# Routing the third token group earlier in its last eight experts, with a second PSUM bank and the first expert slot pulled ahead

## The chip, the cores and the metric

The kernel runs on one core of a Trainium2 chip. The metric is the device time of one execution in microseconds (us). Five engines work side by side, each through its own instructions in order: TensorE (PE), VectorE (DVE), ScalarE (ACT), GpSimd (POOL) and SyncE (SP, which here only issues DMAs). They wait for one another through semaphores.

## The reference

Two decoder layers work on 2,048 tokens (32 sequences of 64) of width 128. Each of the six parts adds to the residual x what it computes from the layer-normalized x. What matters here is the end of the second layer:

```
x = x + linear_attention_causal(norm(x))
# dense experts: all 8 experts run on every token, and a gate weighs them
h = relu(norm(x) @ proj_in[e]);   x += sum_e gate[token, e] * (h @ proj_out[e])
# routed experts: 16 experts, the best 2 of each token, by softmax of logits
logits = norm(x) @ Wr + br;       top 2 -> weights w
y = (silu(xn @ W1[e]) * (xn @ W3[e])) @ W2[e]
x += w * (layernorm(y) * gamma[e] + beta[e])
```

## The kernel before, in words

The 2,048 tokens are 16 tiles of 128, X stays in SBUF, and four tiles make a group, so there are four groups. The stage called "layer" runs three things through each other: the causal attention (tile by tile), the dense experts (8 experts for each of 4 groups, n = 0 to 31) and the routing of finished groups. The stage "experts" then runs the routed experts in 47 slots of 128 rows. The order on each engine is written out by hand in `tensor_layer`, `vector_layer`, `scalar_layer`, `pool_layer`, and then `tensor_experts`, `vector_experts`, `scalar_experts`, `pool_experts`, `sync_experts`. The scheduler is that order alone.

A dense expert n is `ens_widen` (six matmuls into banks 0 and 1, lines 1290 to 1292), `ens_raise` (ReLU by ACT, line 1671), `ens_narrow` (sixteen matmuls into bank 2, line 1300) and `ens_stream` (four DVE instructions that add the gated result to X, line 1438). PE runs widen(n) and then narrow(n-1). Because there is one bank for narrow, narrow(n) waits until stream(n-1) has read it: `PE.wait_ge(e_streamed, G * n)`.

A group g is routed when all 8 dense experts have been added: `route_begin` (statistics, line 1447 on), `route_root` (POOL), `route_apply` (normalized rows, line 1462), `route_turn` (four PE transposes, line 1319), `route_move` and `route_copy` (ACT), `route_score` (logits on PE, line 1328), `route_choose` (best two of 16 on DVE, lines 1472 to 1488), `route_rank` (positions by two pairs of matmuls, lines 1334 and 1335), `route_place` (row numbers `row_at` on DVE, lines 1496 to 1507) and `route_send` (eight indirect DMAs from POOL that scatter the rows into a DRAM table sorted by expert, line 1749). Groups 0 and 1 are routed inside the dense experts of the groups after them. Group 2 is routed inside the last group's experts (n = 24 to 31), group 3 after all of them, inside the first slots. In the last group POOL sends group 1 (two DMAs for each of e = 0 to 3, but without a wait between them) and then group 2.

There is one table `row_at`, so `route_place(g)` waits until the sends of group g-1 have landed, by one count `rows_sent`. When group 2 is placed, `vector_slots` lists the first 9 slots on DVE (lines 1520 to 1562): slots that hold rows of the first three groups alone. SP's `slot_load(0)` waits for that list and for the sends of three groups, and loads 128 rows (line 1998).

A slot is `slot_turn` (PE transpose, line 1819), `slot_x_move` (ACT), `slot_widen` (four matmuls, lines 1826 and 1827), `slot_gate` (SiLU on ACT), `slot_product` (DVE, line 1910), `slot_turn_hidden` (four transposes, line 1836), `slot_hidden_move` (ACT), `slot_narrow` (eight matmuls, line 1844), the layer norm on DVE and POOL, and `slot_answer` (an indirect DMA, line 1972). Step m of the loop runs narrow(m-4), turn(m-1), turn_hidden(m-3), widen(m-2). At m = 2 PE runs `route_turn(3)` ahead of widen(0); ACT runs `route_move(3)` and `route_copy(3)` ahead of the hidden move and the gate of that step; DVE's `slot_product(0)` of m = 2 stands behind `route_apply(3)` of m = 1.

Of the kernel before, what the change touches and what calls it, by code (L numbers as in the profile page):

```python
# [32 lines left out]
G = 4  # L33
# [41 lines left out]
def build(nc, a, out):  # L75
# [4 lines left out]
    with ctx:  # L80
# [92 lines left out]
        row_at = sb("row_at", [P, K1, G], U32)  # L173
# [69 lines left out]
        z_step, z_raised, z_hid, z_logits = Tally(sem("zone_step")), sem("zone_raised"), sem("zone_hid"), sem("zone_logits")  # L243
# [20 lines left out]
        rows_sent, r_scored, r_raised, r_ranked, r_copied = (sem(n) for n in ("rows_sent", "r_scored", "r_raised", "r_ranked", "r_copied"))  # L264
# [698 lines left out]
        def tensor_zone_routes():  # L963
            PE.wait_ge(r_ld.sem, r_ld.n)
            PE.matmul(bank[6][0:R0, 0:B], rw1[:], pooled[:], start=True, stop=True).then_inc(z_hid, 1)
            PE.wait_ge(z_tanh, 1)
            PE.matmul(bank[7][0:B, 0:E0], rh[:], rw2[:], start=True, stop=True).then_inc(z_logits, 1)
# [12 lines left out]
            m.then_inc(z_listed, 1)  # L980
# [40 lines left out]
        def scalar_zones():  # L1021
            ends(ACTE, 2)
            ACTE.wait_ge(r_ld.sem, r_ld.n)
            ACTE.wait_ge(z_hid, 1)
# [13 lines left out]
        def vector_zone_routes():  # L1038
# [10 lines left out]
            DVE.wait_ge(z_logits, 1)  # L1049
# [123 lines left out]
        ups, narrows = banks[:, 0:2, :], bank[2]  # L1173
# [15 lines left out]
        def flat(m):  # L1189
            return m.rearrange("p t e -> p (t e)")  # L1190

# [102 lines left out]
        def ens_narrow(g, e, n):  # L1294
            PE.wait_ge(e_raised, CX * n + CX)
            if n > 0:
                PE.wait_ge(e_streamed, G * n)
            for j in range(G):
                for c in range(CX):
                    m = PE.matmul(narrows[:, j * P:(j + 1) * P], ghid[e % 2][:, c, j * P:(j + 1) * P], wpo[:, e, c, :],  # L1300
                                  start=(c == 0), stop=(c == CX - 1))
# [35 lines left out]
        def keep_busy():  # L1337

            for _ in range(2):
                PE.matmul(narrows[:, 0:P], ident, ident, start=True, stop=True)  # L1340

        def tensor_layer():
# [19 lines left out]
            for n in range(TURNS):  # L1362
# [68 lines left out]
        def ens_stream(g, e, n):  # L1431
# [4 lines left out]
            for j in range(G):  # L1436
                t = g * G + j
                DVE.scalar_tensor_tensor(out=X[:, t, :], in0=narrows[:, j * P:(j + 1) * P], scalar=gate[:, t, e:e + 1], in1=X[:, t, :],  # L1438
# [16 lines left out]
        def route_apply(g):  # L1455
            z = r_step
            if g > 1:
                DVE.wait_ge(rows_sent, (g - 1) * K1 * G * 16)
# [32 lines left out]
        def route_place(g):  # L1491
# [14 lines left out]
            z.on(DVE.tensor_copy(row_at[:], rk[:]))  # L1506
# [57 lines left out]
        def vector_layer():  # L1564
# [22 lines left out]
            for n in range(TURNS):  # L1587
# [3 lines left out]
                if n % 2 == 0:  # L1591
# [3 lines left out]
                    run(lambda n: norm_apply(n1, n), k)  # L1595
                    expert_at(n - 1, ens_stream)
                else:
                    run(causal_stream, k - 2)
                    run(ens_moments, k - 2)
                    if middle and e == 5 or last and e == 3:  # L1600
# [13 lines left out]
                if last and e == 5:  # L1614
# [66 lines left out]
        def route_copy(g):  # L1681
            ACTE.wait_ge(r_step.sem, r_at[g, "normed"])
            if g > 1:
                ACTE.wait_ge(rows_sent, (g - 1) * K1 * G * 16)
# [59 lines left out]
        def route_send(g, tiles=range(G)):  # L1744
            POOL.wait_ge(r_step.sem, r_at[g, "placed"] - 1)
            POOL.wait_ge(r_copied, g + 1)
            for t in tiles:
                for k in range(K1):
                    POOL.indirect_dma_start(a["routed_rows"], bass.IndirectOffsetOnAxis(ap=row_at[:, k, t:t + 1], axis=0),  # L1749
                                            rows[g % 2][:, t, k, :], None).then_inc(rows_sent, 16)  # L1750
# [22 lines left out]
        def pool_layer():  # L1773
# [8 lines left out]
            for n in range(TURNS):  # L1782
# [11 lines left out]
                if g == GROUPS - 1 and e == 5:  # L1794
# [52 lines left out]
        def tensor_experts():  # L1847
# [139 lines left out]
        def slot_load(n):  # L1987
# [3 lines left out]
            if n == 0:  # L1991
                SP.wait_ge(rows_sent, (GROUPS - 1) * K1 * G * 16)
            if n == WHOLE:
                SP.wait_ge(rows_sent, GROUPS * K1 * G * 16)
# [134 lines left out]
```

## Time and profile before

| what | value |
|---|---|
| device time, three runs | median 733.63 us (733.19 to 733.96) |
| the profiled execution | 731.71 us, of it 730.4 us between first and last instruction |
| mean granted TensorE clock | 0.95 of full speed |
| PE, DVE, ACT, POOL busy | 632.0, 449.3, 339.8, 285.9 us |
| share of the span | 87%, 62%, 47%, 39% |

The profile is one execution. Its instruction rows carry the start in microseconds from the first instruction, so one can lay the engines over each other. An engine's idle time before a row is printed in brackets, with what ended it. The dense experts run from about 373 to 538 us, the slots from 538 us, and the last answers are added from 720 us on. The change lies between 510 and 545 us.

### The profile page before, as it was taken

Reading aid. Unit: us, or ns where it says so; the run is one execution under the profiler, and the core shown is the slowest. Engines: PE = TensorE matmul, PEld = TensorE weight load, DVE = VectorE, ACT = ScalarE, POOL = GpSimd, SP = SyncE. Lnnn points to the kernel's source line nnn. Section 1 sums busy time; section 2 is a strip of 40 time slices with the busy share of each in tenths; the row PEclk is TensorE's granted clock in tenths of the full one; section 3 lists DMA queues with packets and bytes.
Section 4 is the critical chain, followed back from the end, with each engine's and each line's share of the span. In section 5 each row is a group of like instructions: output and inputs, shape, how many; then the busy total and the mean of one; then the engine's idle time right before and its main releaser. Section 6 shows DMA issues by size and latency. Waiting matters only on the chain.

```text
span 730.4 us, 20275 instructions
## 1 busy us (share of the span) xinstructions
PE 632.0 (87%) x6543; PEld 497.8 (68%) x6543; DVE 449.3 (62%) x1687; ACT 339.8 (47%) x814; POOL 285.9 (39%) x512
## 2 busy tenths in 40 slices
PE   5996998999559999995899999898967899999980
PEld 3665877777339999984678878687845566666660
DVE  5985899999334444434555667655646666666665
ACT  3643756666226666653445544343332244444440
POOL 3413565565332222214422222431524555555551
PEclk9997999999859999999999999999999799999995
DMA  7491000000099999907930000000111133232225
GB/s 206 80 331 32 20 21 21 18 17 18 1 165 154 171 172 142 136 1 200 372 122 1 2 2 2 16 16 3 41 42 59 56 85 83 81 88 81 81 74 180
DMA packets 86166, 61.96 MB, mean 85 GB/s; under 512 B 21056, under 2 KB 75968, under 8 KB 85936
## 3 DMA queue, kind: packets, MB, share of 16 engines
q1 hardware_dynamic: 81584, 54.01, 35.7%
q0 software_dynamic: 2528, 5.20, 2.0%
q10 hardware_dynamic: 1952, 1.45, 0.7%
q8 instruction: 57, 0.93, 0.6%
q14 instruction: 45, 0.37, 0.2%
HBM read 37.42 MB, written 23.22 MB: 83 GB/s over the span
## 4 chain that ended last, share of the span: by engine, by line
PE 51%; DVE 18%; issue 17%; POOL 8%; ACT 3%; DMA 2%; DVEq 1%; POOLq 0%; ACTq 0%; SPq 0%
PE banks L953 6%; PE banks L1826 5%; PE banks L1827 5%; PE banks L1844 5%; PE banks L1300 3%; PE banks L945 3%; PE banks L1836 3%; DVE top L755 3%; DVE pr L757 2%; DVE tot L767 2%; POOL rstd L313 2%; DVE h L320 2%; POOL routed_rows L1749 2%; PE banks L936 2%; PE banks L938 2%
## 5 line engine op out<-in xcount | busy, mean ns | idle before, releaser
L313 POOL TENSOR_TENSOR rstd<-ve,neghalf 128x1 f32<-128x1 f32 x80 | 45.1, 563 | 173.2 <-DVE ve L307 173.2
L1972 POOL DMA_INDIRECT answers<-yn,answer_at x47 | 49.2, 1048 | 65.7 <-DVE yn L1936 64.1
L1844 PEld LDWEIGHTS banks<-narrow_mem,ghid 128*128 128x128 f32 x376 | 50.0, 195 | 31.1 <-issue 31.1
L1300 PE MATMUL banks<-wpo,ghid 128*128 128x128 f32 x512 | 64.7, 279 | 2.6 <-DVE X L1438 2.6
L1105 DVE TENSOR_TENSOR YT<-YT,banks 128x64 f32 x104 | 23.0, 221 | 70.5 <-PE banks L961 63.0
L1910 DVE TENSOR_TENSOR ghid<-ghid,banks 128x512 f32<-128x512 f32 x47 | 32.3, 686 | 53.9 <-PE banks L1827 53.9
L1300 PEld LDWEIGHTS banks<-wpo,ghid 128*128 128x128 f32 x512 | 60.1, 192 | 5.6 <-issue 2.4
L1139 POOL CAST zx<-HT 128x128 fp32r x104 | 28.6, 300 | 86.5 <-PE banks L938 77.6
L1671 ACT ACTIVATE ghid<-banks 128x512 f32<-128x512 f32 x64 | 38.3, 598 | 51.9 <-PE banks L1292 48.5
L1844 PE MATMUL banks<-narrow_mem,ghid 128*128 x376 | 51.1, 280 | 8.5 <-DVE yn L1928 7.8
L320 DVE TENSOR_SCALAR h<-X,mv,rstd 128x128 f32<-128x128 f32 x80 | 40.4, 516 | 24.4 <-POOL rstd L313 23.5
L953 PE MATMUL banks<-narrow_mem,zhidT 128*128 x416 | 54.9, 275 | 0.0
L1438 DVE SCALAR_TENSOR_TENSOR X<-banks,gate,X 128x128 f32<-128x128 f32 x128 | 35.9, 343 | 26.0 <-PE banks L1300 26.0
L1826 PE MATMUL banks<-w,hT 128*128 x94 | 50.8, 623 | 0.0
L953 PEld LDWEIGHTS banks<-narrow_mem,zhidT 128*128 128x128 f32 x416 | 50.5, 192 | 0.0
L1013 ACT ACTIVATE zhidT<-banks 128x512 f32<-128x512 f32 x52 | 31.1, 597 | 41.9 <-PE banks L945 41.9
L1827 PE MATMUL banks<-w,hT 128*128 x94 | 49.2, 605 | 0.0
L1871 ACT ACTIVATE hT<-banks 128x128 f32<-128x128 f32 x47 | 13.1, 278 | 74.8 <-PE banks L1819 74.8
L327 PE MATMUL banks<-consts,h 128*128 128x128 f32 x80 | 23.6, 320 | 25.7 <-DVE h L320 22.5
L825 ACT ACTIVATE pr<-pr 128x512 f32<-128x512 f32 x32 | 20.2, 631 | 41.1 <-DVE pr L757 41.0
L717 PE MATMUL banks<-wvo,ov 64*64 64x128 f32 x1024 | 33.8, 280 | 6.2 <-ACT ov L840 5.1
L672 PE MATMUL banks<-hT,wqk 128*128 128x128 f32 x256 | 34.5, 291 | 5.1 <-ACT hT L332 5.0
(279 smaller groups left out, 1627.5 us busy)
## 6 DMA issues: line engine op xcount, KB each, us to landing
routed_rows<-pad_row SPq DMA_DIRECT2D x1, 16576.5 KB, 107.0
w<-in_L_ffn_W SPq DMA_DIRECT2D x2, 4096.0 KB, 27.0
gb<-in_gamma_beta SPq DMA_DIRECT2D x47, 128.0 KB, 3.0
xg<-routed_rows SPq DMA_DIRECT2D x47, 64.5 KB
narrow_mem<-in_L_ffn_Wa SPq DMA_DIRECT2D x1, 2048.0 KB, 12.2
wpi<-in_proj_inT SPq DMA_DIRECT2D x1, 1024.0 KB, 18.5
ctxT<-in_ctxT SPq DMA_DIRECT2D x32, 32.0 KB, 2.3
ctxd<-in_ctx SPq DMA_DIRECT2D x32, 32.0 KB, 2.2
```

The costliest lines, as they stand in the source:

```text
L313: POOL.tensor_tensor(z.rstd[n % 2][:], z.ve[n % 2][:], neghalf[:, 0:1], ALU.pow).then_inc(z.root, 1)
L320: DVE.tensor_scalar(z.h_of(n), X[:, n, :], z.mv[n % 2][:, 0:1], z.rstd[n % 2][:, 0:1], ALU.subtract, ALU.mult).then_inc(z.normed, 1)
L672: m = PE.matmul(bank[k][:, j * P:(j + 1) * P], wqk[:, 4 * k + j, :], hT[n % 2][:], start=True, stop=True)
L717: m = PE.matmul(out_sums[(b + g) % 2][b * S:(b + 1) * S, :], ov[n % 2][half, g, j, :], wvo[half, g, j, :], start=(j == 0), stop=(j == JX - 1))
L953: m = PE.matmul(bank[4 + n % 2][:, 0:D], zhidT[n % 2][:, c, :], narrow_mem[:, bass.ds(zone + (E0 * F0 + c * D), D)], start=(c == 0), stop= ...
L1300: m = PE.matmul(narrows[:, j * P:(j + 1) * P], ghid[e % 2][:, c, j * P:(j + 1) * P], wpo[:, e, c, :], start=(c == 0), stop=(c == CX - 1))
L1438: DVE.scalar_tensor_tensor(out=X[:, t, :], in0=narrows[:, j * P:(j + 1) * P], scalar=gate[:, t, e:e + 1], in1=X[:, t, :], op0=ALU.mult, op ...
L1671: ACTE.activation(ghid[n % 2][:, c, :], ups[:, c, :], ACT.Relu).then_inc(e_raised, 1)
L1826: PE.matmul(bank[2 * u][:], hT[u][:], w13[:, 0, bass.ds(e, F1)], start=True, stop=True).then_inc(gate_up, 1)
L1827: PE.matmul(bank[2 * u + 1][:], hT[u][:], w13[:, 1, bass.ds(e, F1)], start=True, stop=True).then_inc(value_up, 1)
L1844: m = PE.matmul(bank[5][:, 0:D], prodT[n % 2][:, c, :], narrow_mem[:, bass.ds(e + c * D, D)], start=(c == 0), stop=(c == C1 - 1))
L1972: POOL.indirect_dma_start(a["answers"], bass.IndirectOffsetOnAxis(ap=answer_at[n % ANSWERS][:, 0:1], axis=0), yn[n % ANSWERS][:], None).th ...
```

## The change

- `row_at` becomes two tables, used by the parity of the group. `rows_sent` becomes two semaphores by parity; `sent_before(engine, g)` waits for the sends of group g-2 (and of those before it with its parity). `route_place`, `route_apply`, `route_copy` and `slot_load` wait by these.
- In the last group's experts, PE's `route_score(2)` moves from before widen(27) to behind widen(26), and `route_rank(2)` from behind narrow(27) to between widen(27) and narrow(26). DVE's `route_choose(2)` moves from e = 3 to e = 2 (before stream(25)), `route_place(2)` from e = 5 to e = 3 (before stream(26)), `vector_slots(0, 9)` from behind stream(28) to behind stream(27). POOL's sends of group 2 stand at e = 4, not 5; nothing else stands between on POOL.
- For n from 24 the second product goes to bank 2 (n even) or bank 3 (n odd), and from n = 25 narrow(n) waits for stream(n-2), not n-1.
- `slot_turn(0)` moves from the slots into the layer, between narrow(30) and narrow(31). It waits for all ReLUs and its rows, no longer for all streams; `slot_turn(1)` has that wait.
- In the slots, PE's `route_turn(3)` moves behind widen(0), and ACT's `route_move(3)` and `route_copy(3)` behind the gate of slot 0.
- Two semaphores of the first layer's router (`z_hid`, `z_logits`) become one, `z_router`.

```diff
-        row_at = sb("row_at", [P, K1, G], U32)
+        row_at = twice("row_at", [P, K1, G], U32)
...
+        rows_sent = [sem(f"rows_sent{u}") for u in range(2)]
...
+        ALONE = (GROUPS - 1) * EX
+        def narrows_of(n):
+            return bank[3] if n >= ALONE and n % 2 else bank[2]
...
+        def sent_before(engine, g):
+            engine.wait_ge(rows_sent[g % 2], g // 2 * K1 * G * 16)
...  ens_narrow
-            if n > 0:
+            if n > ALONE:
+                PE.wait_ge(e_streamed, G * (n - 1))
+                PE.wait_ge(qkv_moved, 3 * T)
+            elif n > 0:
                 PE.wait_ge(e_streamed, G * n)
...  tensor_layer, n even
                     expert_at(n, ens_widen)
+                    if last and e == 2:
+                        route_score(g - 1, n)
                     run(causal_mix, k - 1)
+                    if n == TURNS - 1:
+                        slot_turn(0)
                     expert_at(n - 1, ens_narrow)
...
-                    if middle and e == 6 or last and e == 4:
+                    if middle and e == 6:
                         route_rank(g - 1, n)
...  tensor_layer, n odd
+                    expert_at(n, ens_widen)
                     if last and e == 3:
-                        route_score(g - 1, n)
-                    expert_at(n, ens_widen)
+                        route_rank(g - 1, n)
...  route_place
-            if g > 0:
-                DVE.wait_ge(rows_sent, g * K1 * G * 16)
+            if g > 1:
+                sent_before(DVE, g)
...  vector_layer
+                    if last and e == 2:
+                        route_choose(g - 1)
                     expert_at(n - 1, ens_stream)
...
-                    if middle and e == 7 or last and e == 5:
+                    if middle and e == 7 or last and e == 3:
                         route_place(g - 1)
...
-                if last and e == 5:
+                if last and e == 4:
                     vector_slots(0, WHOLE)
...  pool_layer
-                if g == GROUPS - 1 and e == 5:
+                if g == GROUPS - 1 and e == G:
                     route_send(g - 1)
...  slot_turn
             if n > 1:
                 PE.wait_ge(gated, n - 1)
+            elif n > 0:
+                PE.wait_ge(e_streamed, GROUPS * EX * G)
             else:
                 PE.wait_ge(e_raised, GROUPS * EX * CX)
-                PE.wait_ge(e_streamed, GROUPS * EX * G)
...  tensor_experts
-                run(slot_turn, m - 1, SLOTS)
+                if m > 1:
+                    run(slot_turn, m - 1, SLOTS)
...
+                run(lambda n: slot_widen(n, e[n]), m - 2, SLOTS)
                 if m == 2:
                     route_turn(last, 0, GROUPS * EX)
-                run(lambda n: slot_widen(n, e[n]), m - 2, SLOTS)
...  scalar_experts
+                run(slot_hidden_move, m - 3, SLOTS)
+                run(slot_gate, m - 2, SLOTS)
                 if m == 2:
                     route_move(last)
                     route_copy(last)
-                run(slot_hidden_move, m - 3, SLOTS)
-                run(slot_gate, m - 2, SLOTS)
...  slot_load
             if n == 0:
-                SP.wait_ge(rows_sent, (GROUPS - 1) * K1 * G * 16)
+                for g in range(GROUPS - 3, GROUPS - 1):
+                    sent_before(SP, g + 2)
```

## Rows read from the trace of the kernel before

**Rows 1.** Page, section 4: shares of the chain that ended last, by engine.
```profile
PE 51%; DVE 18%; issue 17%; POOL 8%; ACT 3%; DMA 2%; DVEq 1%; POOLq 0%; ACTq 0%; SPq 0%
```

**Rows 2.** PE timeline, 531 to 543: start, duration, line, tiles, count, [idle before].
```profile
531.37 2.02 PE L1300 MATMUL banks<-wpo,ghid 128*128 128x128 f32 x16 [1.30 <-DVE X L1438]
534.70 2.02 PE L1300 MATMUL banks<-wpo,ghid 128*128 128x128 f32 x16 [1.31 <-DVE X L1438]
538.04 0.30 PE L1819 MATMUL banks<-consts,xg 128*128 128x128 f32 x1 [1.31 <-DVE X L1438]
538.59 0.33 PE L1819 MATMUL banks<-consts,xg 128*128 128x128 f32 x1 [0.25 <-DMA xg<-routed_rows]
541.03 1.15 PE L1319 MATMUL banks<-consts,rows 128*128 128x128 f32 x4 [2.12 <-DVE rows L1462]
541.98 1.91 PE L1826 MATMUL banks<-w,hT 128*128 x2
```

**Rows 3.** DVE timeline, 536 to 546, same columns.
```profile
536.76 1.12 DVE L1438 SCALAR_TENSOR_TENSOR X<-banks,gate,X 128x128 f32<-128x128 f32 x4 [2.21 <-PE banks L1300]
...
540.54 1.11 DVE L1462 TENSOR_SCALAR rows<-X,mv,rstd 128x128 f32<-128x128 f32 x4 [0.98 <-POOL rstd L1742]
...
541.83 0.16 DVE L1905 TENSOR_TENSOR places<-aside,xg 128x1 f32<-128x1 f32 x1
545.07 0.69 DVE L1910 TENSOR_TENSOR ghid<-ghid,banks 128x512 f32<-128x512 f32 x1 [3.08 <-PE banks L1827]
```

**Rows 4.** Windows: stretch, length, busy PE, PEld, DVE, ACT, POOL, PEclk, DMA.
```profile
530.00:538.00 8.00, 4.12 (x33) 3.72 (x32) 3.55 (x14) 1.89 (x3) 3.06 (x4) 1.00 0.16 47
541.00:544.00 3.00, 2.96 (x7) 1.80 (x8) 0.95 (x6) 1.19 (x3) 0.00 (x0) 0.50 0.12 29
572.00:578.00 6.00, 5.82 (x17) 4.29 (x18) 2.11 (x8) 1.47 (x3) 3.16 (x6) 0.50 0.30 89
580.00:590.00 10.00, 10.00 (x53) 6.66 (x53) 6.31 (x26) 4.62 (x10) 5.42 (x10) 1.00 0.32 79
```

**Rows 5.** PE timeline, 512 to 519: narrow(25), score(2), widen(27), narrow(26).
```profile
512.33 1.95 PE L1300 MATMUL banks<-wpo,ghid 128*128 128x128 f32 x16
514.12 0.96 PE L1328 MATMUL banks<-wr,chosen 128*128 128x16 f32 x8
514.93 0.48 PE L1290 MATMUL banks<-HT,wpi_high 128*128 128x512 f32 x1
...
516.41 1.95 PE L1300 MATMUL banks<-wpo,ghid 128*128 128x128 f32 x16
```

**Rows 6.** ACT timeline at 511: the move of group 2's transposed rows.
```profile
511.14 0.60 ACT L1679 ACTIVATE chosen<-banks 128x512 f32<-128x512 f32 x1 [3.29 <-PE banks L1319]
```

**Rows 7.** DVE timeline, 515 to 531: choose, place and slot list of group 2.
```profile
515.36 0.22 DVE L1472 TENSOR_TENSOR lg<-banks,br 128x64 f32<-128x64 f32 x1
...
517.66 0.80 DVE L1488 TENSOR_TENSOR earlier<-earlier,both 128x16 f32<-128x16 f32 x4
...
522.77 0.21 DVE L1496 TENSOR_TENSOR place<-banks,next_row 128x64 f32<-128x64 f32 x1
...
526.41 0.15 DVE L1520 TENSOR_TENSOR size<-next_row,consts 1x16 f32<-1x16 f32 x1
...
530.10 1.12 DVE L1438 SCALAR_TENSOR_TENSOR X<-banks,gate,X 128x128 f32<-128x128 f32 x4
```

**Rows 8.** POOL timeline, 518 to 534: group 1's last send, group 2's first and last.
```profile
518.57 0.96 POOL L1749 DMA_INDIRECT routed_rows<-rows,row_at  x1 [0.30 <-issue]
524.18 0.95 POOL L1749 DMA_INDIRECT routed_rows<-rows,row_at  x1 [4.66 <-DVE next_row L1507]
...
533.02 0.96 POOL L1749 DMA_INDIRECT routed_rows<-rows,row_at  x1 [0.30 <-issue]
```

**Rows 9.** SP queue timeline, 535 to 537: the loads of slots 0 and 1.
```profile
535.58 0.38 SPq L1998 DMA_DIRECT2D xg<-routed_rows  x1
...
536.75 0.35 SPq L1998 DMA_DIRECT2D xg<-routed_rows  x1
```

More of the change, by code:

```diff
@@ L240, in build @@
         wza_rounded, wza_lowered = sem("wza_rounded"), sem("wza_lowered")
[L243 removed]
+        z_step, z_raised, z_router = Tally(sem("zone_step")), sem("zone_raised"), sem("zone_router")
         z_tanh, pad_made, z_ranked, z_listed = sem("zone_tanh"), sem("pad_made"), sem("zone_ranked"), sem("zone_slots_listed")
@@ L263, in build @@
         e_widened, e_raised, e_narrowed, e_streamed = (sem(n) for n in ("e_widened", "e_raised", "e_narrowed", "e_streamed"))
-        rows_sent, r_scored, r_raised, r_ranked, r_copied = (sem(n) for n in ("rows_sent", "r_scored", "r_raised", "r_ranked", "r_copied"))
+        rows_sent = [sem(f"rows_sent{u}") for u in range(2)]
+        r_scored, r_raised, r_ranked, r_copied = (sem(n) for n in ("r_scored", "r_raised", "r_ranked", "r_copied"))
         r_rooted, r_turned, r_moved = sem("r_rooted"), sem("r_turned"), sem("r_moved")
@@ L964, in tensor_zone_routes @@
             PE.wait_ge(r_ld.sem, r_ld.n)
-            PE.matmul(bank[6][0:R0, 0:B], rw1[:], pooled[:], start=True, stop=True).then_inc(z_hid, 1)
+            PE.matmul(bank[6][0:R0, 0:B], rw1[:], pooled[:], start=True, stop=True).then_inc(z_router, 1)
             PE.wait_ge(z_tanh, 1)
-            PE.matmul(bank[7][0:B, 0:E0], rh[:], rw2[:], start=True, stop=True).then_inc(z_logits, 1)
+            PE.matmul(bank[7][0:B, 0:E0], rh[:], rw2[:], start=True, stop=True).then_inc(z_router, 1)
             PE.wait_ge(z_step.sem, z_at["counted"])
@@ L1023, in scalar_zones @@
             ACTE.wait_ge(r_ld.sem, r_ld.n)
-            ACTE.wait_ge(z_hid, 1)
+            ACTE.wait_ge(z_router, 1)
             ACTE.activation(rh[:], bank[6][0:R0, 0:B], ACT.Tanh, bias=rb1[:, 0:1], scale=1.0 / S).then_inc(z_tanh, 1)
@@ L1048, in vector_zone_routes @@
             DVE.wait_ge(r_ld.sem, r_ld.n)
-            DVE.wait_ge(z_logits, 1)
+            DVE.wait_ge(z_router, 2)
             z.on(DVE.tensor_tensor(zl[:], bank[7][0:B, 0:E0], rb2[:], ALU.add))
@@ L1172, in build @@
         spread1, out1, sums1 = bank[6][:, 0:2 * P], bank[6][:, 2 * P:3 * P], bank[6][:, 3 * P:3 * P + H1]
-        ups, narrows = banks[:, 0:2, :], bank[2]
+        ups = banks[:, 0:2, :]
+        ALONE = (GROUPS - 1) * EX
+        def narrows_of(n):
+            return bank[3] if n >= ALONE and n % 2 else bank[2]
         logits = bank[7][:, 3 * P:3 * P + G * E1].rearrange("p (t e) -> p t e", t=G)
@@ L1299, in ens_narrow @@
                 for c in range(CX):
-                    m = PE.matmul(narrows[:, j * P:(j + 1) * P], ghid[e % 2][:, c, j * P:(j + 1) * P], wpo[:, e, c, :],
+                    m = PE.matmul(narrows_of(n)[:, j * P:(j + 1) * P], ghid[e % 2][:, c, j * P:(j + 1) * P], wpo[:, e, c, :],
                                   start=(c == 0), stop=(c == CX - 1))
@@ L1339, in keep_busy @@
             for _ in range(2):
-                PE.matmul(narrows[:, 0:P], ident, ident, start=True, stop=True)
+                PE.matmul(narrows_of(0)[:, 0:P], ident, ident, start=True, stop=True)
         def tensor_layer():
@@ L1437, in ens_stream @@
                 t = g * G + j
-                DVE.scalar_tensor_tensor(out=X[:, t, :], in0=narrows[:, j * P:(j + 1) * P], scalar=gate[:, t, e:e + 1], in1=X[:, t, :],
+                DVE.scalar_tensor_tensor(out=X[:, t, :], in0=narrows_of(n)[:, j * P:(j + 1) * P], scalar=gate[:, t, e:e + 1], in1=X[:, t, :],
                                          op0=ALU.mult, op1=ALU.add).then_inc(e_streamed, 1)
@@ L1457, in route_apply @@
             if g > 1:
-                DVE.wait_ge(rows_sent, (g - 1) * K1 * G * 16)
+                sent_before(DVE, g)
                 DVE.wait_ge(r_copied, g - 1)
@@ L1502, in route_place @@
                 z.on(DVE.tensor_reduce(rk[:, k, :], hots[k][:], AX.X, ALU.add))
-            if g > 0:
-                DVE.wait_ge(rows_sent, g * K1 * G * 16)
+            if g > 1:
+                sent_before(DVE, g)
             DVE.wait_ge(z.sem, z.n)
-            z.on(DVE.tensor_copy(row_at[:], rk[:]))
+            z.on(DVE.tensor_copy(row_at[g % 2][:], rk[:]))
             z.on(DVE.tensor_tensor(next_row[:], next_row[:], totals, ALU.add))
@@ L1599, in vector_layer @@
                     run(ens_moments, k - 2)
-                    if middle and e == 5 or last and e == 3:
+                    if middle and e == 5:
                         route_choose(g - 1)
                     run(lambda n: norm_apply(ne, n), k - 2)
-                    if middle and e == 7 or last and e == 5:
+                    if middle and e == 7 or last and e == 3:
                         route_place(g - 1)
@@ L1683, in route_copy @@
             if g > 1:
-                ACTE.wait_ge(rows_sent, (g - 1) * K1 * G * 16)
+                sent_before(ACTE, g)
             ACTE.activation(rows[g % 2][:, :, 1, 0:D], rows[g % 2][:, :, 0, 0:D], ACT.Copy).then_inc(r_copied, 1)
@@ L1748, in route_send @@
                 for k in range(K1):
-                    POOL.indirect_dma_start(a["routed_rows"], bass.IndirectOffsetOnAxis(ap=row_at[:, k, t:t + 1], axis=0),
-                                            rows[g % 2][:, t, k, :], None).then_inc(rows_sent, 16)
+                    POOL.indirect_dma_start(a["routed_rows"], bass.IndirectOffsetOnAxis(ap=row_at[g % 2][:, k, t:t + 1], axis=0),
+                                            rows[g % 2][:, t, k, :], None).then_inc(rows_sent[g % 2], 16)
         def pool_causal_tables():
@@ L1991, in slot_load @@
             if n == 0:
-                SP.wait_ge(rows_sent, (GROUPS - 1) * K1 * G * 16)
+                for g in range(GROUPS - 3, GROUPS - 1):
+                    sent_before(SP, g + 2)
             if n == WHOLE:
-                SP.wait_ge(rows_sent, GROUPS * K1 * G * 16)
+                sent_before(SP, GROUPS + 1)
             if n > 1:
```

## The prediction

> **What bounds the kernel now.** I read the chain of waits by engine first. PE holds half of it, DVE less than a fifth [rows 1]. A change that leaves PE's work as it is can therefore save only where PE waits on the chain, so next comes PE's timeline around the edits. There the reader is to see one wait after another: 1.30, 1.31 and 1.31 us for DVE's streams ahead of narrow(30), narrow(31) and the first slot's transpose, then 2.12 us for group 3's normalized rows, and only then widen(0), at 541.98 [rows 2]. DVE's timeline of the same stretch shows who suffers: product(0) waits 3.08 us for widen(0) and starts at 545.07, although DVE was through with everything ahead of it at 541.99 (541.83 + 0.16) [rows 3]. The windows come last. PE's clock was granted in full from 530 to 538 with PE busy 4.12 of 8 us. It stood at 0.50, that is 1.2 instead of 2.4 GHz, from 541 to 544, after the almost idle stretch ahead of it, and again from 572 to 578. From 580 on PE is busy 10.00 of 10 us at the full clock [rows 4]: the slots are PE-bound there, no wait is left that could swallow a shift, so what product(0) gains the end gains. I follow that one instruction.
>
> **The change part by part, first the rows of slot 0.** Score(2) now stands behind widen(26), which ends where narrow(25) began, at 512.33. Its input is moved by 511.14 + 0.60 = 511.74, so it does not wait [rows 5, 6]. It costs PE 0.81 us (514.12 to 514.93) and its result is there 0.96 us after its start, at 513.29 [rows 5]. Choose(2) takes from 515.36 to 517.66 + 0.80, 3.10 us [rows 7], so it ends at 516.40. Meanwhile PE runs narrow(25), 1.79 us (512.33 to 514.12), and widen(27), 1.48 us (514.93 to 516.41) [rows 5]: 513.14 + 1.79 + 1.48 = 516.41. Rank(2) meets its input at that moment; the wait that it adds ahead of narrow(26) is about 0.05 us. Rank's four matmuls I bound by score's eight, 0.81 us, and they only change place. DVE streams expert 25 (1.12 us, [rows 3]) to 517.5 and then places; from place to the first send took 524.18 - 522.77 = 1.41 us [rows 7, 8], so group 2 could be sent from 518.9. Without the second table its cast would stand and wait for group 1's last send, which starts at 518.57 and has to land first; the parity of table and count takes that wait away. But POOL is still busy with group 1: the next send can start one pitch after 518.57. The pitch is (533.02 - 524.18) / 7 = 1.26 us [rows 8], so group 2 starts at 519.83, not 524.18, and its last send at 519.83 + 8.84 = 528.67, not 533.02. That is 4.35 us earlier, and POOL, not the routing, decides it. The load of slot 0 was issued 535.58 - 533.02 = 2.56 us after the last send, and rows land 538.59 - 536.75 = 1.84 us after their issue (slot 1, which PE waited for) [rows 2, 8, 9]. So slot 0's rows are there at 528.67 + 2.56 + 1.84 = 533.07. The slot list takes 530.10 - 526.41 = 3.69 us [rows 7]. Behind stream(27) it is through by about 527, ahead of the load's 531.2.
>
> **Two banks.** From rank to the end of narrow(30) PE has narrow(26) and four pairs widen and narrow: 516.45 + 0.81 + 1.79 + 4 x 3.27 = 532.1 at the latest, where it was 533.4 (531.37 + 2.02). Narrow(n) then waits for stream(n-2). The tightest is narrow(30), from 530.3: stream(28) stands behind the slot list, 522.3 (end of narrow(27)) + 1.12 + 3.69 + 1.12 = 528.2. So all of these waits go, but what is late next is the rows: slot_turn(0) stands ahead of narrow(31) on PE and holds it until 533.07. With 0.30 us for the transpose, narrow(31) starts at 533.4 and takes 2.06 to the stream (534.70 to 536.76) [rows 2, 3]. Stream(31) starts at 535.46 and not 536.76: **-1.30 us**. The two banks alone would free up to 1.30 + 1.31 us; the wait for the rows gives a part of it back.
>
> **Widen(0) ahead of route_turn(3).** slot_turn(1) waits for stream(31): 535.46 + 1.28 (536.76 to 538.04, [rows 2, 3]) = 536.74. Widen(0) follows at about 537.3 and not behind the rows of group 3. Before, it took from 541.98 to product(0) at 545.07, 3.09 us, at 0.50 of the clock [rows 2 to 4]; even so slow it is done at 540.4. DVE meanwhile applies and notes, with everything 1.30 us earlier: 541.99 - 1.30 = 540.69. Product(0) then starts at 540.75 and DVE is what bounds it. Against 545.07 that is **-4.32 us**: 1.30 from the stream and 3.02 from the order. Reading slot 0's expert number is in no row; widen(0) at the full clock would need half of 3.09 and be done at 538.8, so anything from 0 to 1.9 us fits before DVE's 540.7, and I take nothing for it. ACT's gate(0) handles a tile of the size that took 0.60 us [rows 6], after the first half of widen(0) (at the latest 537.3 + 1.55 at the slow clock), and is done at 539.5. Route_turn(3) waits for rows from 540.54 - 1.30 on as before and ends with its 1.15 us by about 541.5, when product(0) hands over (540.75 + 0.69 = 541.44). Route_move and route_copy on ACT then lie beside widen(1). Score(3), choose, place and send follow with their old distances.
>
> **At nothing.** The second table, the split count and the merged router semaphore add no instruction with work; SP's second wait is met before its first. All three touch only waits on engines that stand waiting for something later anyway, and no row could show them; I bound them by the smallest thing the rows resolve, 0.05 us to either side.
>
> **Sum.** 731.71 - 4.32 = 727.39 for an execution like the profiled one, whose span is 730.4 with 1.3 us around it. The median of the runs is 733.63, 1.92 above it; I put the same -4.32 there: **729.3 us**.
>
> **The unknown costs.** Sixteen sends in a row are not in the trace; eight were, and the last of these was followed by the load in 2.56 us, so I take no backlog. From the other side each us of lateness of the last send costs one us. The clock: if PE falls to 0.50 for widen(1), it pays half of 3.09, +1.5 us; if also for narrow(31), +2.0 more. From 572 to 578 PE did 5.82 us of work at 0.50 [rows 4]; if that stretch runs at the full clock, -2.9.
>
> **Rivals.**
>
> *The clock gives part of it back.* PE now stands from about 532.1 to 533.1 for the rows, from 535.5 to 536.7 for the stream and again ahead of route_turn(3) and of turn_hidden(0). For it: after 538.9 PE stood until 541.03 and the clock fell. Against it: three waits of 1.3 us from 530 to 538 did not lower it [rows 2, 4], and the new stretch is no emptier. It would give 729.3 + 1.5 to 3.5, about 731.8. The Trainium skill, page "TensorE: Matmul & The Clock Gate", section "HAM oscillation — how this bites in real kernels", says that bursts of matmuls with waits between them can drop back to the slow clock, so that each burst starts slow; it speaks against an order that adds a wait between two bursts. By that rule the time is this rival's 731.8; the trace agrees with it at 541, and not at 530 to 538.
>
> *The stretch at 572 runs faster.* It comes 4.3 us earlier against whatever grants the clock. If it stays at the full clock, 729.3 - 2.9 = 726.4.
>
> *It doesn't do what it says.* If group 2's sends start no earlier, rows come at 533.02 + 4.40 = 537.42, narrow(31) is held by slot_turn(0) until 537.7, stream(31) starts at 539.8, 3.0 later than before, and the 3.0 of the order are used up: 733.6. For it: POOL sends without a break. Against it: the send waited 4.66 us for place [rows 8].
>
> *Slower.* The queue head: slot_turn(0) blocks PE, and with it the last expert and group 3's routing, until the rows are in. If sixteen sends without a break back up, each send is later by the same amount. The point from which it decides is rows at 537.4, a pitch of 1.26 + 4.35 / 7 = 1.88 us; at twice the pitch, 2.52, the last send starts 8.8 later, and the time is 729.3 + 8.8 = 738.1. Against it: the pitch within the eight is even, and the load followed the last one closely [rows 8, 9].
>
> **How the numbers follow.** Forecast 0.62, its own range 727.8 to 730.8 (its clock terms by half). Clock gives back 0.15. Faster at 572 0.10. Doesn't do what it says 0.08. Slower 0.05. A difference of 0.2%, about 1.5 us, is what a measurement of this kernel can tell from none. Faster by more means under 732.2: 0.62 + 0.10 + two thirds of 0.15 = 0.82. Within it: 0.08 + the last third 0.05 = 0.13. Slower: 0.05. The range runs from 726.4 to 732.4 and leaves out the last two cases and the ends of the clock's, some 0.2.
>
> **What would show it.** Right: sends of group 2 right behind group 1's, from 519.8 to about 529.6; slot 0's load issued near 531.2; no wait for X ahead of narrow(25) to (30); slot_turn(0) near 533.1 with a wait of 1 us for DMA; stream(31) near 535.5; widen(0) near 537.3; product(0) near 540.8 without a wait for PE; and from there every row 4.3 us earlier. Wrong: a gap on POOL between the two groups' sends; rows after 535; a wait of product(0) for widen(0); PE's clock at 0.50 through widen(1); or a longer slow stretch behind it.

## The result and the profile after

The changed kernel took 726.83 us (median of 20 runs, 721.27 to 729.44). The kernel before took 730.60 us (median of 20, 726.87 to 734.98; the three runs shown first, with their median of 733.63, are among the twenty). The ratio is 0.9926, 95% interval 0.9907 to 0.9945: faster. The medians lie 3.8 us apart, the means 4.8, and the ratio is 5.4 us of 730.60 (4.0 to 6.8 by its interval). The profiled span fell by 7.1 us, from 730.4 to 723.3. Most of this part is about why 7.1, 3.8 and the forecast −4.32 are three different numbers.

The first row to look at lies ahead of the change. It is group 2's route_turn on PE (before, then after), the last step that both kernels do in the same way. Columns are start, duration, line, tiles, count, and idle time before.

```profile
510.09 1.01 PE L1319 MATMUL banks<-consts,rows 128*128 128x128 f32 x4 [0.95 <-DVE rows L1462]
```
```profile
507.27 1.01 PE L1332 MATMUL banks<-consts,rows 128*128 128x128 f32 x4 [0.95 <-DVE rows L1479]
```

The profile after is 2.82 us ahead before any of the reordered steps has run; ahead of this row the kernels differ only in semaphores and tables that add no work. I take that off when I read a step, and I measure a stage that begins here and ends with product(0). PE's rows of the changed stage, after, are score(2), rank(2), slot_turn(0), narrow(31), slot_turn(1), widen(0) and group 3's route_turn:

```profile
509.51 0.96 PE L1341 MATMUL banks<-wr,chosen 128*128 128x16 f32 x8
...
513.60 0.42 PE L1347 MATMUL banks<-earlier,ones 128*128 128x80 f32 x2
...
530.42 0.33 PE L1839 MATMUL banks<-consts,xg 128*128 128x128 f32 x1 [1.63 <-DMA xg<-routed_rows]
530.59 1.96 PE L1313 MATMUL banks<-wpo,ghid 128*128 128x128 f32 x16
533.86 0.30 PE L1839 MATMUL banks<-consts,xg 128*128 128x128 f32 x1 [1.31 <-DVE X L1455]
534.34 1.12 PE L1846 MATMUL banks<-w,hT 128*128 x2 [0.18 <-DVE stat L1464]
...
536.86 1.01 PE L1332 MATMUL banks<-consts,rows 128*128 128x128 f32 x4 [0.54 <-DVE rows L1479]
```

Beside [rows 2]: the waits for X ahead of narrow(30) and narrow(31) are gone, a wait of 1.63 us for slot 0's rows has come, and widen(0) stands ahead of group 3's transposes. DVE's rows of stream(31), of the note that stands ahead of product(0), and of product(0) itself, which no longer waits for PE as it did in [rows 3]:

```profile
532.58 1.13 DVE L1455 SCALAR_TENSOR_TENSOR X<-banks,gate,X 128x128 f32<-128x128 f32 x4 [2.63 <-PE banks L1313]
...
537.66 0.16 DVE L1926 TENSOR_TENSOR places<-aside,xg 128x1 f32<-128x1 f32 x1
537.74 0.69 DVE L1931 TENSOR_TENSOR ghid<-ghid,banks 128x512 f32<-128x512 f32 x1
```

On POOL, group 1's last send and group 2's first and last now follow each other without a gap ([rows 8] had 4.66 us):

```profile
515.74 0.96 POOL L1768 DMA_INDIRECT routed_rows<-rows,row_at  x1 [0.30 <-DVE next_row L1524]
517.00 0.96 POOL L1768 DMA_INDIRECT routed_rows<-rows,row_at  x1 [0.30 <-issue]
...
525.83 0.96 POOL L1768 DMA_INDIRECT routed_rows<-rows,row_at  x1 [0.30 <-issue]
```

SP issued the load of slot 0 at 528.53:

```profile
528.53 0.38 SPq L2020 DMA_DIRECT2D xg<-routed_rows  x1
```

The windows of PE's clock after (columns as in [rows 4]) cover the head of the queue, widen(0) and widen(1), a stretch later in the slots, and the full slots:

```profile
527.00:535.00 8.00, 4.87 (x37) 4.09 (x36) 3.48 (x17) 2.44 (x4) 0.00 (x0) 1.00 0.10 26
537.00:541.00 4.00, 3.50 (x17) 2.06 (x16) 1.66 (x9) 2.46 (x5) 0.00 (x0) 1.00 0.14 37
564.00:571.00 7.00, 6.16 (x18) 4.39 (x19) 2.74 (x11) 1.47 (x3) 3.56 (x6) 0.53 0.26 76
580.00:590.00 10.00, 10.00 (x53) 6.73 (x52) 6.03 (x24) 4.74 (x10) 5.58 (x11) 1.00 0.33 81
```

The stage took 545.07 − 510.09 = 34.98 us before and 537.74 − 507.27 = 30.47 after: **−4.51 us**. From product(0) to the end it was 185.33 and 185.59 (spans of 730.40 and 723.33), at a mean granted clock of 0.93 in both, so nothing was handed back. The span's −7.1 is −2.82 ahead of the change, −4.51 in it and +0.26 behind it. On the chain PE still holds 51%, and DVE 17% for 18% in [rows 1].

### The profile page after: what moved, and what is told of

The parts are those of the page before. It is cut to its first block, busy times and chain, and to the rows that moved or that the text cites. A ratio compares the mean times of both kernels' runs of the same rounds, so it can differ in the third digit from the quotient of the medians.

```text
span 723.3 us, 20275 instructions
## 1 busy us (share of the span) xinstructions
PE 626.2 (87%) x6543; PEld 493.3 (68%) x6543; DVE 450.8 (62%) x1687; ACT 340.0 (47%) x814; POOL 285.3 (39%) x512
## 4 chain that ended last, share of the span: by engine, by line
PE 51%; DVE 17%; issue 17%; POOL 8%; ACT 3%; DMA 3%; DVEq 1%; POOLq 0%; ACTq 0%; SPq 0%
PE banks L954 6%; PE banks L1846 5%; PE banks L1864 5%; PE banks L1847 5%; PE banks L946 3%; PE banks L1856 3%; POOL routed_rows L1768 3%; DVE top L756 2%; DVE pr L758 2%; PE banks L1313 2%; DVE tot L768 2%; POOL rstd L314 2%; DVE h L321 2%; PE banks L937 2%; PE banks L939 2%
## 5 line engine op out<-in xcount | busy, mean ns | idle before, releaser
L1846 PE MATMUL banks<-w,hT 128*128 x94 | 49.7, 612 | 0.2 <-DVE stat L1464 0.2
L1847 PE MATMUL banks<-w,hT 128*128 x94 | 48.6, 599 | 0.0
L673 PE MATMUL banks<-hT,wqk 128*128 128x128 f32 x256 | 32.5, 280 | 6.1 <-ACT hT L333 6.0
```

The source lines that it names most:

```text
L673: m = PE.matmul(bank[k][:, j * P:(j + 1) * P], wqk[:, 4 * k + j, :], hT[n % 2][:], start=True, stop=True)
L1846: PE.matmul(bank[2 * u][:], hT[u][:], w13[:, 0, bass.ds(e, F1)], start=True, stop=True).then_inc(gate_up, 1)
L1847: PE.matmul(bank[2 * u + 1][:], hT[u][:], w13[:, 1, bass.ds(e, F1)], start=True, stop=True).then_inc(value_up, 1)
```

## Experiments

The theory: the stage's gain is the sum of an order term (widen(0) ahead of group 3) and a layer term (rows and banks), and each can be had alone. What the whole execution shows beyond the stage is where it stands at the stage's start, which the reordered steps can't have moved. The rivals: the terms cover one another, the clock gives a part back, or later slots hold the rest. "Stage" below is route_turn(2) to product(0), read from each kernel's own profile. The runs fell into three sessions, each on another chip: the first four experiments, the next three, and the last two. Each ratio is against the kernel before in the same session.

How far can one profile's stage be trusted? The same stage came again in kernels that differ only elsewhere: 30.47 and 30.65 us (after, and after with matmuls in the slots), 28.50 three times, but 34.98 and 35.64 for the order of before, where PE's clock was low for 3 us in the first and for 10 in the second. Counts of matmuls beside a row are the trace's: a float32 matmul of the kernel is two instructions there, so the sixteen of a narrow are eight matmuls of the kernel. In the filler experiments below, twenty and thirteen are matmuls of the kernel.

### The order alone, and the rest alone

The first kernel is before with only this, and the second is after with this undone:

```diff
+  run(lambda n: slot_widen(n, e[n]), m - 2, SLOTS)
   if m == 2:
       route_turn(last, 0, GROUPS * EX)
-  run(lambda n: slot_widen(n, e[n]), m - 2, SLOTS)
...  scalar_experts
+  run(slot_hidden_move, m - 3, SLOTS)
+  run(slot_gate, m - 2, SLOTS)
   if m == 2:
       route_move(last)
       route_copy(last)
-  run(slot_hidden_move, m - 3, SLOTS)
-  run(slot_gate, m - 2, SLOTS)
```

> The kernel before with one part of the change alone: in the slots PE runs route_turn(3) behind widen(0), and ACT runs route_move(3) and route_copy(3) behind the gate of slot 0. Measure: the stage from the first transpose of route_turn(2) to product(0), 34.98 us before (510.09 to 545.07) and 30.47 with the whole change (507.27 to 537.74). Theory (two terms that add up, 3.02 by the order and 1.30 by the earlier rows with two banks): the stage takes 34.98 - 3.0 = 32.0, product(0) follows DVE's notes without a wait for PE, and the time falls by about 3.0. Rival (the order is worth nothing while the streams are late, since route_turn(3) then waits behind widen(0)): 34.9, no change. Rival (the gain was a lucky clock): no change in the stage at the full clock.

> The changed kernel without the part above: route_turn(3) stands ahead of widen(0) again, and ACT's move and copy ahead of the gate; the earlier routing of group 2, the two tables, the two banks and the earlier slot_turn(0) stay. Theory (the terms add up): stage 34.98 - 1.3 = 33.7, time 1.3 us under the kernel before and 3.0 over the changed one; stream(31) comes as early as in the changed kernel, and product(0) waits about 3 us for widen(0), at the lower clock as before. Rival (the earlier rows carry the gain): stage about 31, time 4 us under the kernel before.

Order alone: route_turn(2) and product(0).

```profile
511.25 1.01 PE L1319 MATMUL banks<-consts,rows 128*128 128x128 f32 x4 [0.94 <-DVE rows L1462]
```
```profile
543.07 0.69 DVE L1910 TENSOR_TENSOR ghid<-ghid,banks 128x512 f32<-128x512 f32 x1
```

The rest alone: route_turn(2), route_turn(3) and widen(0) on PE, then product(0) on DVE.

```profile
513.72 1.01 PE L1332 MATMUL banks<-consts,rows 128*128 128x128 f32 x4 [0.94 <-DVE rows L1479]
...
543.27 1.16 PE L1332 MATMUL banks<-consts,rows 128*128 128x128 f32 x4 [2.70 <-DVE rows L1479]
544.23 1.92 PE L1846 MATMUL banks<-w,hT 128*128 x2
```
```profile
547.28 0.69 DVE L1931 TENSOR_TENSOR ghid<-ghid,banks 128x512 f32<-128x512 f32 x1 [3.05 <-PE banks L1847]
```

The stage is 31.82 us with the order alone (−3.16) and 33.56 with the rest alone (−1.42). The two make −4.58, and both together made −4.51: they add. The times were 0.9941 [0.991, 0.9972] and 0.9981 [0.9951, 1.001]; the second can't be told from no change. In the kernel without the order, the first half of widen(0) takes 1.92 us behind an idle stretch (1.12 in the changed kernel) and product(0) waits 3.05 us for the whole, as in [rows 2, 3]. So the 3 us of the order are product(0)'s wait for a widen(0) that starts behind group 3's rows and runs slow.

### The first slot's transpose behind the last expert

```diff
-  if n == TURNS - 1:
-      slot_turn(0)
   expert_at(n - 1, ens_narrow)
+  if n == TURNS - 1:
+      slot_turn(0)
```

> The changed kernel with slot_turn(0) behind narrow(31) and no longer ahead of it. Theory (the queue head: slot_turn(0) holds narrow(31) until the rows are in, 1.63 us of wait in the changed kernel's profile, and that costs the end as much): narrow(31) follows narrow(30) at once, stream(31) comes 1.9 us earlier (1.63 and the transpose), slot_turn(0) finds its rows, stage 30.47 - 1.9 = 28.6, time 1.9 us under the changed kernel. Rival (slot 0's rows bound product(0), whatever PE does first): stage 30.5, same time as the changed kernel.

PE at the queue's head, then the stage's ends, route_turn(2) and product(0):

```profile
530.09 3.73 PE L1313 MATMUL banks<-wpo,ghid 128*128 128x128 f32 x32
533.70 0.33 PE L1839 MATMUL banks<-consts,xg 128*128 128x128 f32 x1
535.13 0.30 PE L1839 MATMUL banks<-consts,xg 128*128 128x128 f32 x1 [1.10 <-DVE X L1455]
```
```profile
510.50 1.01 PE L1332 MATMUL banks<-consts,rows 128*128 128x128 f32 x4 [0.95 <-DVE rows L1479]
```
```profile
539.00 0.69 DVE L1931 TENSOR_TENSOR ghid<-ghid,banks 128x512 f32<-128x512 f32 x1
```

Narrow(30) and narrow(31) are one row of 32 matmuls: PE does not stand between them, and the transpose then waits for nothing. The stage is 28.50 us, 1.97 shorter than in the changed kernel. The time is 0.9882 [0.984, 0.9923], median 723.92; that interval overlaps the changed kernel's, so the 1.97 us are shown by the stage and not by the runs. The head of the queue is the price that the prediction put into "what is late next", and nothing obliged the kernel to pay it.

### One table

```diff
-  if g > 1:
-      sent_before(DVE, g)
+  if g > 0:
+      sent_before(DVE, g + 1)       # row_at[0] for every group
```

> The changed kernel with one table of row numbers, so that place(2) waits until group 1's sends have landed. Theory (POOL decides when group 2 goes out as long as the table is free; with one table the wait decides): the last send of group 1 starts 8.47 us after route_turn(2) and lands 2.4 us later; the cast comes 3 us later than in the changed kernel, group 2's sends 1.7 us later, slot 0's rows and narrow(31) behind them as well: stage 30.47 + 1.7 = 32.2, time 1.7 us over the changed kernel. Rival (the sends have slack and the tables buy nothing): stage 30.5, same time.

POOL's last send of group 1 and first of group 2, then PE at the queue's head, then windows of the wait and of what follows it, and the stage's ends:

```profile
520.33 0.95 POOL L1768 DMA_INDIRECT routed_rows<-rows,row_at  x1 [0.30 <-issue]
523.81 0.95 POOL L1768 DMA_INDIRECT routed_rows<-rows,row_at  x1 [2.53 <-DVE next_row L1524]
```
```profile
537.19 0.33 PE L1839 MATMUL banks<-consts,xg 128*128 128x128 f32 x1 [3.81 <-DMA xg<-routed_rows]
537.35 3.56 PE L1313 MATMUL banks<-wpo,ghid 128*128 128x128 f32 x16
```
```profile
533.00:537.00 4.00, 0.38 (x4) 0.18 (x2) 1.13 (x4) 0.53 (x1) 0.61 (x1) 1.00 0.15 42
537.00:540.50 3.50, 3.31 (x17) 3.32 (x17) 0.00 (x0) 0.28 (x1) 0.00 (x0) 0.56 0.09 19
```
```profile
511.86 1.01 PE L1332 MATMUL banks<-consts,rows 128*128 128x128 f32 x4 [0.94 <-DVE rows L1479]
```
```profile
546.11 0.69 DVE L1931 TENSOR_TENSOR ghid<-ghid,banks 128x512 f32<-128x512 f32 x1
```

The stage is 34.25 us, 3.78 longer than in the changed kernel, where 1.7 was expected. Sends start 523.81 − 511.86 = 11.95 us behind route_turn(2), not 517.00 − 507.27 = 9.73. PE then stands 3.81 us instead of 1.63, 2.18 more. The other 1.60 is narrow(31), 3.56 us for the same sixteen matmuls that took 1.96: after a wait of 3.8 us they ran at 0.56 of the clock, and after 1.63 us at 1.00. That is my first rival, at work in this kernel. The Trainium skill, page "TensorE: Matmul & The Clock Gate", section "HAM oscillation — how this bites in real kernels", describes it: a burst that follows a wait for a DMA starts throttled. This kernel's trace agrees, with narrow(31) at 3.56 us; in the changed kernel a wait for the same DMA, of 1.63 us, was followed by 1.96 us at the full clock. The time was 0.9973 [0.9944, 1.0003]: without the second table the gain is no longer to be told from none.

### One bank

```diff
-  return bank[3] if n >= ALONE and n % 2 else bank[2]
+  return bank[2]                    # and narrow(n) waits for stream(n-1)
```

> The changed kernel with one bank for the last experts' second product: narrow(n) waits for stream(n-1) again. Theory (the two banks are mostly hidden behind the wait for slot 0's rows): the slot list on DVE holds stream(28), so narrow(29) comes 1.4 us later and narrow(31) waits for stream(30), but PE had 1.6 us of wait for the rows there anyway; narrow(31) comes 0.9 us later than in the changed kernel, stage (first transpose of route_turn(2) to product(0)) 30.47 + 0.9 = 31.4, time 0.9 us over the changed kernel. Rival (the two banks are what gains the streams their 1.30 us and more): narrow(31) 1.30 + 1.31 us later, stage 33.

PE's three narrows that wait, then the stage's ends:

```profile
516.51 2.02 PE L1310 MATMUL banks<-wpo,ghid 128*128 128x128 f32 x16 [0.43 <-DVE X L1452]
...
527.93 2.02 PE L1310 MATMUL banks<-wpo,ghid 128*128 128x128 f32 x16 [1.33 <-DVE X L1452]
...
534.60 2.02 PE L1310 MATMUL banks<-wpo,ghid 128*128 128x128 f32 x16 [1.20 <-DVE X L1452]
```
```profile
509.13 1.01 PE L1329 MATMUL banks<-consts,rows 128*128 128x128 f32 x4 [0.95 <-DVE rows L1476]
```
```profile
541.81 0.69 DVE L1928 TENSOR_TENSOR ghid<-ghid,banks 128x512 f32<-128x512 f32 x1
```

Three waits came back, 0.43, 1.33 and 1.20 us, and the wait for slot 0's rows went. The stage is 32.68 us, +2.21. I had expected +0.9, so the rival, with its 33, came nearer. With one bank the earlier routing costs 0.86 us against the order alone (31.82) in these two profiles: choose, place and the slot list stand ahead of the streams on DVE, and narrows wait behind them. So bank and earlier routing are one edit, not two: the bank is what pays for it. The time was 0.9949 [0.9917, 0.9982].

### The slow stretch in the slots

Later in the changed kernel's profile, at 564 to 571, PE is granted 0.53. Twenty matmuls whose result is not read are put ahead of narrow(3) and narrow(4), to ask whether that stretch is what sets one execution apart from another.

```diff
+  if m in (7, 8):
+      for _ in range(20):
+          PE.matmul(bank[6][:, 0:P], ident, ident, start=True, stop=True)
```

> The changed kernel with twenty small matmuls into an unused bank ahead of each of narrow(3) and narrow(4), where PE waits 3.94 and 3.21 us for group 3's sends on POOL; nothing reads their result. Theory (the spread of executions and 3 us of every one are TensorE's lower clock: the stretch of 6.8 us at 0.50 that begins around narrow(4) comes from the waits ahead of it): no stretch at 0.50 behind product(0) but the one at the end; from product(0) to narrow(4) 27.1 us as in the changed kernel, to narrow(5) 30.3 and not 33.15; time 2.8 us under the changed kernel, and a smaller spread of executions than its 8 us. Rival (the matmuls stand in the way): narrow(3) or narrow(4) starts later, time up to 2 us over the changed kernel. Rival (the clock there does not matter): same time.

```profile
558.00:576.00 18.00, 17.86 (x131) 15.21 (x130) 11.59 (x42) 3.82 (x8) 12.68 (x18) 1.00 0.23 72
```
```profile
558.79 4.63 PE L1875 MATMUL banks<-consts 128*128 128x128 f32 x40
```

The stretch is at the full clock, and product(0) to narrow(5) took 30.36 us for 33.15, as expected. Over the runs no gain can be seen: 0.9918 [0.9883, 0.9952] beside the change's 0.9926. That interval is too wide to exclude the 2.8 us put down. The runs spread as before (standard deviation 2.73 for 2.18 us), and the profiled execution, which lacks the stretch, is with 728.14 us one of the two slowest of the seven. The order-alone and one-table kernels have no filler and took 30.18 and 30.33 us there, so not every execution has the slow stretch. This part of the theory fell: the spread is not set here. What the stretch is worth over the runs stays open.

### Group 3 routed one step earlier

The kernel with the transpose behind the last expert, with PE's score(3) ahead of widen(1) and rank(3) ahead of turn_hidden(1), and with DVE's choose and place one step earlier (shown here in short):

```diff
-  if m == 3: route_choose(last)
-  if m == 4: route_place(last)
+  if m == 2: route_choose(last)     # behind slot_product
+  if m == 3: route_place(last)
```

> The changed kernel with slot_turn(0) behind narrow(31), and with group 3 routed a step earlier: route_score(3) ahead of widen(1), route_choose(3) behind product(0), route_rank(3) ahead of turn_hidden(1), route_place(3) behind product(1). Theory (POOL's eight sends of group 3 hold narrow(3) and narrow(4), and they start when place(3) is through): the sends start 1.5 to 2.6 us earlier against product(0) (9.97 us behind it in the changed kernel), narrow(4) comes 1.5 to 2.6 us earlier (27.1 us behind product(0) there), and the time is as much under that of the kernel with slot_turn(0) moved alone. Rival (choose holds product(1) and with it PE by as much): narrow(4) and the time as there, or up to 1.2 us later.

```profile
544.44 1.04 POOL L1768 DMA_INDIRECT routed_rows<-rows,row_at  x1 [0.18 <-issue]
```

Group 3's first send starts 8.91 us behind product(0) (9.97 in the changed kernel) and narrow(4) 26.06 us behind it (27.10): 1.0 us, less than the 1.5 to 2.6 expected. The runs can't tell the 1 us: 0.9883 [0.9851, 0.9914], median 723.01.

### The start of the execution

Where do the 2.82 us ahead of the reordered steps come from? The windows of 57 to 75 us, in the cross attention, stand here in the order before, after, and the filler kernel of 558 us:

```profile
57.00:75.00 18.00, 13.97 (x190) 12.51 (x194) 10.93 (x27) 7.61 (x17) 7.55 (x12) 0.72 0.11 24
```
```profile
57.00:75.00 18.00, 13.03 (x294) 10.99 (x298) 12.33 (x30) 9.19 (x19) 9.70 (x15) 1.00 0.11 25
```
```profile
57.00:75.00 18.00, 14.12 (x173) 12.60 (x174) 9.02 (x22) 5.62 (x13) 6.26 (x10) 0.53 0.10 22
```

At a clock of 1.00 PE has done 294 matmuls in these 18 us, at 0.72 190, at 0.53 173. Over the kernels, this clock goes with the start of route_turn(2): 1.00 with 507.27 and 507.03, 0.91 with 509.13, 0.72 with 510.09, 510.50, 511.25 and 511.86, 0.63 with 513.72, 0.53 with 513.41. The same layer-norm step on POOL behind that window (before, then after) shows when the lead arises:

```profile
88.85 0.55 POOL L313 TENSOR_TENSOR rstd<-ve,neghalf 128x1 f32<-128x1 f32 x1 [3.05 <-DVE ve L307]
```
```profile
85.95 0.55 POOL L314 TENSOR_TENSOR rstd<-ve,neghalf 128x1 f32<-128x1 f32 x1 [3.06 <-DVE ve L308]
```

At 46 us the lead was 0.28 us, at 89 us it is 2.90. It is not the only stretch that differs, though the expectation below says so: from 184 to 191 us the clock is 0.76 before and 1.00 after, from 330 to 345 it is 0.89 and 0.66, and the lead swings between 4.19 us at 198 and 1.65 at 345 before it is 2.82. So the next kernel is before, with thirteen matmuls at the start of the cross attention and nothing else:

```diff
+  fill(3)      # at two steps: ahead of the first norm's transpose, ahead of the first scores
+  fill(7)      # ahead of the second cross_query
```

> The kernel before, with thirteen small matmuls into an unused bank where PE stands at the start of the cross attention (3 ahead of the first norm's transpose, 3 ahead of the first scores, 7 ahead of the second query); nothing reads their result. Theory (the base: what moved the kernel before by 8 us between executions is whether TensorE runs at 0.50 of its clock for 3 to 17 us from about 57 us on; route_turn(2), up to which the profiles differ in nothing but that, starts at 507.0 to 507.3 without such a stretch and at 509.1, 510.1 to 511.9, 513.4 and 513.7 with 3.4, 10.2, 13.6 and 17.1 us of it): no such stretch, route_turn(2) at about 507, the mean over the runs 3 us under the kernel before (727.5 for 730.5) and a standard deviation under its 2.4 to 2.7. Rival (the stretch comes of itself, whatever PE does there): a stretch at 57 as before, same mean and spread. Rival (the matmuls delay the queries): route_turn(2) at 511 or later.

```profile
57.00:75.00 18.00, 14.92 (x303) 12.86 (x306) 12.14 (x32) 9.46 (x20) 9.94 (x15) 1.00 0.11 25
...
536.00:546.00 10.00, 8.64 (x17) 4.28 (x18) 2.33 (x10) 3.19 (x6) 0.09 (x1) 0.50 0.17 46
```

The stretch is at the full clock, route_turn(2) starts at 505.76, 4.3 us earlier, and over the runs the mean fell by 3.06 us, as expected (729.91 of 12 runs for 732.96 of 17; ratio 0.9959 [0.9937, 0.9981], which is 1.4 to 4.6 us). The spread did not shrink (2.16 for 1.60 us), and the slow stretch around route_turn(3) and widen(0), 3 us long in [rows 4], took 10 us here, from 536 on. The clock at the start shifts a whole execution by microseconds; that it sets all of the spread is not so.

### Both, as the best version

The last kernel is the one with group 3 earlier, with the filler at the start, and with 9 and 12 matmuls ahead of narrow(3) and narrow(4).

> All that gained, together: the changed kernel with slot_turn(0) behind narrow(31), group 3 routed a step earlier, the matmuls at the start of the cross attention, and 9 and 12 of them ahead of narrow(3) and narrow(4) (20 each were too long for the first wait). Theory (the terms add up): stage from route_turn(2) to product(0) 28.5, from product(0) to narrow(4) 26.1 and to narrow(5) 29.3, route_turn(2) at about 507, time 730.5 - 4.4 - 1.9 - 1.0 - 3 = 720, less up to 1.5 for the lower clock around narrow(4). Rival (the fillers take back what they give): 723, as without them.

```profile
553.00:562.00 9.00, 6.25 (x42) 5.17 (x43) 7.74 (x27) 1.47 (x3) 6.52 (x9) 1.00 0.21 63
```

Here the clock held 1.00; in the changed kernel's profile the same window had 0.81. The median of 6 runs is 721.08 us, 0.9843 [0.9815, 0.9871] of the kernel before, where 720 was put down, and the stage is 28.50 us. It is faster than the kernel before, and its interval lies under the changed kernel's. That the matmuls in the slots add to it is not shown: product(0) to narrow(5) is 29.31 us with them and 29.29 in the kernel with group 3 earlier, which lacks them, and the two kernels' intervals overlap.

## Why the prediction was right and where it was wrong

**Right: the steps.** With the 2.82 us of the earlier start taken off, what was put down and what came (us):

| step | predicted | put 2.82 earlier | after |
|---|---|---|---|
| first send of group 2 | 519.83 | 517.01 | 517.00 |
| last send of group 2 | 528.67 | 525.85 | 525.83 |
| load of slot 0 issued | 531.23 | 528.41 | 528.53 |
| slot_turn(0) | 533.07 | 530.25 | 530.42 |
| stream(31) | 535.46 | 532.64 | 532.58 |
| widen(0) | 537.3 | 534.5 | 534.34 |
| product(0) | 540.75 | 537.93 | 537.74 |

POOL's pitch decided the sends, not the routing. The wait for the rows took the place of the waits for X, and it was 1.63 us, not the 1 us put there: PE was through with narrow(30) earlier than "at the latest", and the load followed the last send by 2.70 us, not 2.56. Product(0) became bound by DVE. The stage gave −4.51 for −4.32, and −1.36 of it came from the stream (−1.30 predicted). One size was off without harm: widen(0) at the full clock took 1.98 us (534.34 to 536.32), not half of 3.09, because the 0.50 of [rows 4] ends before that 3.09 does; the slack ahead of DVE took it.

**Right: the rivals that did not come.** Group 2's sends followed group 1's at once, which refutes "it doesn't do what it says", and the sixteen kept a pitch of 1.26 us, which refutes "slower". "The clock gives part of it back" did not happen at widen(1) (1.00 from 537 to 541), but the one-table kernel, with 2.2 us more of waiting, paid it at narrow(31). "The stretch at 572 runs faster" did not come in the profile: the same matmuls at 564 to 571 had 0.53. Its 726.4 lies nearer to the measured 726.83 than the forecast does; two other kernels' profiles lack the second slow stretch there, so how many of the twenty executions had it is not known.

**Wrong: the base.** The step that failed is "The median of the runs is 733.63, 1.92 above it; I put the same −4.32 there: 729.3 us". Over 20 runs the kernel before has a median of 730.60, so the term that was to lift the sum from the profiled execution to a run was mis-sized: +1.92 was put, and −1.11 (730.60 − 731.71) was measured. The error is 729.3 − 726.83 = 2.5 us: 3.03 too much in the base, less 0.55 because the medians fell by 3.77 and not 4.32. It puts 726.83 under the forecast's own range by 1.0. The gain itself was not mis-sized: −4.32 lies inside the 4.0 to 6.8 us of the ratio. By the profiled execution alone the sum was 727.39, 0.6 us off, and that closeness is in part luck, since its 731.71 is 1.11 above the median. Three runs 0.8 us apart looked like a firm base, and they were not: of the other seventeen only two reach 733.2. The mean of the kernel before was 730.40, 730.88 and 732.96 us in the three later sessions (three chips; chip and session can't be told apart here), and the twenty runs of it span 8 us. For the kernel after, span and mean granted clock go together over its 20 runs (correlation −0.87, some 4.1 us for each 0.01: 721.27 us at 0.962, 729.44 at 0.948). The matmuls at the start of the execution moved the mean by 3 us; what draws the rest of the spread, and why three runs agreed on its upper part, stays open.

**Missed: what the change left on the table.** The prediction saw slot_turn(0) hold the last expert and took it as given; moving it behind narrow(31) was worth 1.97 us more of the stage.

## What to carry to other kernels

Follow one instruction from the edit to the bound stage, and give each step its own row: here all seven came within 0.2 us. Put the forecast on a base as wide as the runs allow, and read it against a row ahead of the change, so that a difference that the change cannot have made is taken off. Before a wait is put at the head of a busy engine's queue, ask who could stand ahead of it; and where an earlier step needs a buffer, count the buffer and the step as one edit.

## What the runs showed of the hardware that was not expected

- A wait of 1.63 us on PE left the next sixteen matmuls at 1.96 us; a wait of 3.81 us made the same sixteen 3.56 us, at 0.56 of the clock over that window.
- Half-clock time early in an execution is not made up at once: the lead of the profile after was 2.90 us at 89 us and 2.85 at 169. Route_turn(2) starts between 507.0 and 513.7 us in kernels whose work ahead of it is the same, in the order of PE's clock at 57 to 75 us but for one pair (513.72 at 0.63, 513.41 at 0.53). Other slow stretches ahead of it differ too. Thirteen small matmuls at 57 to 75 us brought 3.06 us in the mean.
- Twenty 128x128 float32 matmuls are 40 instructions in the trace and took 4.63 us, 0.116 us for each instruction.
- Sixteen indirect DMAs in a row kept a pitch of 1.26 us on POOL, as eight did.
